# Turning the normalised activations: TensorE transposes or DMA transposes

## What was changed

The high and low float16 halves of `xn` are now made in token layout, from `xn` in SBUF, into two slots of `xn_part`, which lies in the part of `act32` that is free at that time. SyncE then turns each half with a DMA transpose, SBUF to SBUF, into `xn_t`: two for each tile, eight for each block, ahead of the last store of a block. TensorE's turns are gone, and `ffn_up` waits for the transposes. The loop of SyncE's stream is unrolled.

```diff
--- before.py
+++ after.py
@@ -126,6 +126,7 @@
         ids_raw = h1[0:TOK // P, 2, 0:P].bitcast(i32)
         ids_f = h1[0:TOK // P, 3, 0:P]
         squares = act32[:, 0, :, :]
+        xn_part = act32[:, 1, :, :].rearrange("p k t -> p (k t)").bitcast(f16).rearrange("p (s r c) -> p s r c", s=2, r=2)
         tmp_h = h_t[:, :, :, :].rearrange("p s k t -> p (s k t)").bitcast(f32).rearrange("p (s c) -> p s c", c=DM)
         proj_t = tmp_h[:, 0:4, :]
         gate_th = tmp_h[:, 4:6, :]
@@ -183,7 +184,7 @@
         veps_done = sem("veps_done")
         rstd_done = sem("rstd_done")
         xn_done = sem("xn_done")
-        xn_turned = sem("xn_turned")
+        xn_turned = [sem(f"xn_turned{s}") for s in range(2)]
         xn_hi_done = sem("xn_hi_done")
         xn_lo_done = sem("xn_lo_done")
         f1_ready = sem("f1_ready")
@@ -258,17 +259,27 @@
             sp.wait_ge(onehot_ready, 1)
             sp.dma_start(ids_bc[:, :], ids[BT:2 * BT].partition_broadcast(P)).then_inc(ids_loaded, 16)
 
-            def store(b):
+            def turn_xn(n):
+
                 for t in range(TT):
+                    for s, part_done in enumerate((xn_hi_done, xn_lo_done)):
+                        sp.wait_ge(part_done, TT * n + t + 1)
+                        sp.dma_start_transpose(out=xn_t[:, s, :, t * P:(t + 1) * P], in_=xn_part[:, s, t % 2, :]).then_inc(xn_turned[t % 2], 16)
+
+            def store(b, t0=0, t1=TT):
+                for t in range(t0, t1):
                     sp.wait_ge(out_done, TT * b + t + 1)
-                    sp.dma_start(out_rows[bass.ds(b * BT + t * P, P), :], out_sb[:, t % 2, :]).then_inc(out_slot_dma[t % 2], 16)
-
-            with sp.Fori(0, NB - 2) as b:
-
-                sp.wait_ge(onehot_ready, b + 2)
-                sp.dma_start(ids_bc[:, :], ids[bass.ds((b + 2) * BT, BT)].partition_broadcast(P)).then_inc(ids_loaded, 16)
-                store(b)
-            store(NB - 2)
+                    sp.dma_start(out_rows[b * BT + t * P:b * BT + (t + 1) * P, :], out_sb[:, t % 2, :]).then_inc(out_slot_dma[t % 2], 16)
+
+            turn_xn(0)
+            for b in range(NB - 1):
+                if b + 2 < NB:
+
+                    sp.wait_ge(onehot_ready, b + 2)
+                    sp.dma_start(ids_bc[:, :], ids[(b + 2) * BT:(b + 3) * BT].partition_broadcast(P)).then_inc(ids_loaded, 16)
+                store(b, 0, TT - 1)
+                turn_xn(b + 1)
+                store(b, TT - 1)
             store(NB - 1)
             for s in range(2):
                 sp.wait_ge(out_slot_dma[s], 16 * (1 + NB * TT // 2))
@@ -434,9 +445,11 @@
                 nc.scalar.activation(h_t[:, 0, c, :], z[:, c % 4, :, :].rearrange("p s t -> p (s t)"), ACT.Copy).then_inc(h_hi_done, 1)
 
             def xn_hi(n, t):
-                act.wait_ge(xn_turned, TT * n + t + 1)
-                nc.scalar.activation(xn_t[:, 0, :, t * P:(t + 1) * P], quarter[t % 2].rearrange("p (k v) -> p k v", k=KD),
-                                     ACT.Copy, scale=S_XN).then_inc(xn_hi_done, 1)
+                act.wait_ge(xn_done, TT * n + t + 1)
+                if t >= 2 or not isinstance(n, int):
+
+                    act.wait_ge(xn_turned[t % 2], 32 * (2 * n + t // 2))
+                nc.scalar.activation(xn_part[:, 0, t % 2, :], xn[:, t % 2, :], ACT.Copy, scale=S_XN).then_inc(xn_hi_done, 1)
 
             def quantise(b, p):
 
@@ -604,15 +617,14 @@
                 dve.wait_ge(rstd_done, TT * n + t + 1)
                 if t >= 2 or not isinstance(n, int):
 
-                    dve.wait_ge(xn_turned, TT * n + t - 1)
+                    dve.wait_ge(xn_lo_done, TT * n + t - 1)
                 nc.vector.tensor_scalar(xn[:, t % 2:t % 2 + 1, :], h1[:, bass.ds(slot + t, 1), :], mv[:, t, 0:1], rstd[:, t:t + 1],
                                         ALU.subtract, ALU.mult).then_inc(xn_done, 1)
 
             def xn_lo(n, t):
                 dve.wait_ge(xn_hi_done, TT * n + t + 1)
-                tile = slice(t * P, (t + 1) * P)
-                nc.vector.scalar_tensor_tensor(xn_t[:, 1, :, tile], quarter[t % 2].rearrange("p (k v) -> p k v", k=KD), S_XN,
-                                               xn_t[:, 0, :, tile], ALU.mult, ALU.subtract).then_inc(xn_lo_done, 1)
+                nc.vector.scalar_tensor_tensor(xn_part[:, 1, t % 2, :], xn[:, t % 2, :], S_XN, xn_part[:, 0, t % 2, :],
+                                               ALU.mult, ALU.subtract).then_inc(xn_lo_done, 1)
 
             def act_lo(b, p):
 
@@ -813,19 +825,13 @@
                     mm = mix(mix_bank[t % 2], t, k)
                 mm.then_inc(y_ready, 1)
 
-            def turn_xn(n, t):
-                pe.wait_ge(xn_done, TT * n + t + 1)
-                if t >= 2:
-
-                    pe.wait_ge(xn_lo_done, TT * n + t - 1)
-                turn(quarter[t % 2], xn[:, t % 2, :]).then_inc(xn_turned, 1)
-
             def ffn_up(b, f, low):
 
                 p, j = f // 2, f % 2
                 if f == 0:
 
-                    pe.wait_ge(xn_lo_done, TT * (b + 1))
+                    for s in range(2):
+                        pe.wait_ge(xn_turned[s], 64 * (b + 1))
                 if p >= 2 and j == 0:
 
                     pe.wait_ge(quant_done, NP * b + p - 1)
@@ -885,8 +891,6 @@
             mix_chunk(KI - 1)
 
             pe.wait_ge(unit_lo, UNITS - WOUT0)
-            for t in range(TT):
-                turn_xn(0, t)
             pe.wait_ge(low_known, 2)
 
             def blocks(low):
@@ -907,17 +911,11 @@
                             gather_gate(n, chunk_at[i - 1])
                     mix_tile(b, 0)
                     mix_tile(b, 1)
-                    turn_xn(n, 0)
                     mix_tile(b, 2)
-                    turn_xn(n, 1)
                     mix_tile(b, 3)
 
                     pe.wait_ge(h1_done, TT * n + 3)
-                    ffn_down(b, 3, low, 0, KF // 4)
-                    turn_xn(n, 2)
-                    ffn_down(b, 3, low, KF // 4, 3 * KF // 4)
-                    turn_xn(n, 3)
-                    ffn_down(b, 3, low, 3 * KF // 4, KF)
+                    ffn_down(b, 3, low)
                 last = NB - 1
                 for f in range(KF):
                     ffn_up(last, f, low)
```

## The computation

```python
h = rms_norm(rms_norm(emb_table[x]) @ proj_weight.T)      # per token id
xi, gate = split(layernorm(h) @ w_in.T)
h = h + (silu(causal_conv4(xi) + conv_b) * D * silu(gate)) @ w_out.T
xn = (h - mean(h)) / sqrt(var(h) + 1e-5)                  # layernorm, per token
a = gelu(round((xn @ W1.T) / 0.1) * 0.1)                  # clipped to 16 bits
out = h + a @ W2.T                                        # float32
```

## The kernel as it stood

| | |
|---|---|
| time, median of 2 runs | 1470.16 us (1469.96 to 1470.36) |
| profiled execution: time beside span | 1470.36 us, span 1470.4 us |
| TensorE matmuls busy | 1418.5 us, 96% |
| VectorE busy | 885.2 us, 60% |
| ScalarE busy | 702.5 us, 48% |
| GpSimd busy | 291.8 us, 20% |
| mean granted TensorE clock | 0.989 |
| DMA, mean over the span | 37 GB/s |

### Profiler output for the unedited kernel

One profiled execution on the slowest core, in us unless ns is written; L12 is line 12 of the kernel. 1 busy time (PEld: TensorE's weight loads), 2 busy tenths in 40 slices (PEclk: granted clock), 3 DMA queues, 4 the chain that ended last, 5 costly groups with the idle time before them and its releaser, 6 DMA issues.

```text
span 1470.4 us, 18826 instructions
## 1 busy us (share of the span) xinstructions
PE 1418.5 (96%) x6689; PEld 667.0 (45%) x6689; DVE 885.2 (60%) x1240; ACT 702.5 (48%) x941; POOL 291.8 (20%) x338
## 2 busy tenths in 40 slices
PE   7875999999999999999999999999999999999999
PEld 4542444444444444444444444444444444444444
DVE  0883847575574857557484765748475674847531
ACT  4773618163461817346181734618173552717242
POOL 0221213122121312122031212203121220312100
PEclk9997999999999999999999999999999999999999
DMA  8500100010000001010000101000010100001000
GB/s 279 200 30 16 33 26 29 21 43 21 28 30 21 29 21 43 21 32 25 21 29 21 43 21 37 20 21 29 21 43 21 42 15 21 29 21 36 21 8 29
DMA packets 27312, 55.07 MB, mean 37 GB/s; under 512 B 4704, under 2 KB 4768, under 8 KB 27296
## 3 DMA queue, kind: packets, MB, share of 16 engines
q1 hardware_dynamic: 22176, 38.07, 7.5%
q0 software_dynamic: 5120, 16.78, 3.7%
HBM read 37.80 MB, written 17.04 MB: 37 GB/s over the span
## 4 chain that ended last, share of the span: by engine, by line
PE 76%; DVE 10%; ACT 7%; issue 6%; DMA 1%; POOL 0%; DVEq 0%; ACTq 0%; SPq 0%; POOLq 0%
PE py L849 30%; PE py L796 22%; PE pf L836 14%; DVE z L579 4%; PE pf L692 3%; DVE a_t L620 3%; PE pg L790 3%; PE px L780 2%; ACT quant L447 2%; ACT act L458 2%; DVE z L586 2%; DVE z L589 1%; ACT z L417 1%; ACT th L425 1%; DMA a_t<-n_L_tok_proj_weight_dram 1%
## 5 line engine op out<-in xcount | busy, mean ns | idle before, releaser
L836 PE MATMUL pf<-xn_t,w1t 128*128 128x512 f16 x2048 | 470.9, 380 | 7.1 <-issue 7.1
L849 PE MATMUL py<-w2t,a_t 128*128 128x512 f16 x2048 | 466.7, 379 | 0.0
L579 DVE SCALAR_TENSOR_TENSOR z<-px,cw,z 128x510 f32<-128x510 f32 (+2 forms) x384 | 286.5, 746 | 102.2 <-ACT z L417 93.2
L796 PE MATMUL py<-wot,h_t 128*128 128x512 f16 x1488 | 330.0, 379 | 0.0
L836 PEld LDWEIGHTS pf<-xn_t,w1t 128*128 128x128 f16 x2048 | 200.8, 98 | 250.1 <-issue 9.7
L849 PEld LDWEIGHTS py<-w2t,a_t 128*128 128x128 f16 x2048 | 200.2, 98 | 235.1
L301 POOL TENSOR_TENSOR h_t<-z,h_t 128x512 f16<-128x512 f32 x128 | 163.9, 1280 | 710.4 <-ACT h_t L434 710.0
L438 ACT ACTIVATE xn_t<-pf 128x512 f16<-128x512 f32 x64 | 38.2, 597 | 426.8 <-PE pf L692 426.8
L796 PEld LDWEIGHTS py<-wot,h_t 128*128 128x128 f16 x1488 | 144.1, 98 | 170.6 <-issue 6.8
L620 DVE TENSOR_TENSOR a_t<-act,a_t 128x1024 f16<-128x1024 f32 x128 | 184.3, 1440 | 56.8 <-ACT act L458 56.8
L417 ACT ACTIVATE z<-px,cb,cw 128x512 f32<-128x512 f32 x128 | 98.6, 771 | 106.0 <-PE px L780 106.0
(11 more groups left out here) (92 smaller groups left out, 606.1 us busy)
## 6 DMA issues: line engine op xcount, KB each, us to landing
out_dram<-out_sb SPq DMA_DIRECT2D x64, 256.0 KB, 2.0
a_t<-in_L_ffn_W_dram SPq DMA_DIRECT2D x8, 1024.0 KB, 5.6
a_t<-in_L_attn_w_in_dram SPq DMA_DIRECT2D x4, 1024.0 KB, 10.9
ids_bc<-in_x_dram SPq DMA_DIRECT2D x16, 256.0 KB, 3.4
a_t<-in_L_attn_w_out_dram SPq DMA_DIRECT2D x2, 1024.0 KB, 5.2
a_t<-n_L_tok_proj_weight_dram SPq DMA_DIRECT2D x1, 1024.0 KB, 8.2
resid<-tok_rows,ids_blk POOLq DMA_INDIRECT x64, 3.6
quant<-in_L_attn_D_dram SPq DMA_DIRECT2D x1, 512.0 KB, 10.5
```

The costliest lines, as they stand in the source:

```text
L579: nc.vector.scalar_tensor_tensor(zc[:, :, j:T], px[:, :, 0:T - j], cw[:, c, last_tap - j:TAPS - j], zc[:, :, j:T], ALU.mult, ALU.add).then ...
L796: mm = nc.tensor.matmul(bank[:, :], h_t[:, s, k, t * P:(t + 1) * P], wot[:, w, k, :], start=(k == 0 and s == w), stop=(k == KI - 1 and s = ...
L836: mm = nc.tensor.matmul(pf[p % 2][:, j, :], w1t[:, w, k, cols], xn_t[:, s, k, :], start=(k == 0 and w == s), stop=(k == KD - 1 and (w, s) ...
L849: mm = nc.tensor.matmul(py[t % 2][:, :], a_t[:, s, k, tile], w2t[:, w, k, :], start=(k == 0 and s == w), stop=(k == KF - 1 and (s, w) == p ...
```

## Forecast, written ahead of the run

TensorE was taken to bound the kernel where the change acts. The late landing outweighed the block's saving by 0.4 to 0.9 us, 6 to 13 us over 15 blocks, about 7 on top of 1470: 1477 us, range 1449 to 1525.

## Timing with the edit

The kernel now needs 1.7% more time.

The changed kernel takes 1497.17 us (2 runs, 1497.01 to 1497.34) against 1470.16 us: ratio 1.0173, 95% interval 1.0154 to 1.0192. It is slower by 27.0 us, within 2%. In the two kept traces the span grows from 1470.4 to 1494.8 us, by 24.4 us. The other 2.6 us are not in these traces: in fourteen other executions of the kernel before the span is 2.2 us shorter than the time (1467.9 us beside 1470.1), as in the changed kernel (1494.8 beside 1497.0), and only the kept trace of the kernel before has a span as long as its time. In which stretch it is the longer one is not known.

A forecast was written before the change was run, and what follows sets the result against it.

The forecast's parts named there:

- Saved on TensorE: Four steps of 0.43 us for normalised tiles leave TensorE in each of 15 repeated blocks: 26 us.
- The first block, about 1 us saved: The first block's turns lie beside other start-up waits, so removing them is worth only about 1 us.
- From the last tile to the landing: At a block's end, low half ready about 5.0 us into the last down projection, its transpose landing 4.0 to 4.5 later.
- Lost for each block, 0.4 to 0.9 us: Net loss at each block's end from the last tile's late transpose: 6 to 13 us over 15 blocks.
- The way to the other side: Transposes take 3 us or more of queue each; last two or all eight waited for: 1515 us; over 2% slower 0.27.

## Afterwards

### Why the prediction was off, point by point

The change takes the transposes of the normalised tiles off TensorE and gives them to DMA transposes; it was predicted at 1477 us (1449 to 1525) and took 1497.17 us, against 1470.16 before.

**The main cause.** At the end of each of the 15 repeated blocks TensorE stands still for 2.33 us, waiting for the second of the last tile's two DMA transposes, and behind 8 of the 15 waits its granted clock falls from 2.4 to 1.2 GHz for 3.41 us. The wait, less the turns that it replaced, is 0.75 us a block (86.20 us against 85.45), 11 us; the falls are 8 x 1.68 = 13 us. Together they make up the 24.4 us between the spans of the two kept traces (1470.4 and 1494.8 us). Three runs show it. With ten matmuls of no use put into the gap, and the transposes landing as late as ever, the clock did not fall and the kernel took 1483.06 us. With the last tile alone turned on TensorE again, neither the wait nor the falls were there, and it took 1449.53 us. With the high half's products ahead of the low half's, the gap was 1.01 us, there was no fall, and it took 1462.9 us.

**Saved on TensorE: right.** Four steps of 0.43 us a block, 26 us in all, were predicted to go. In the run with the last tile back on TensorE, three of the four are gone and no wait is left: a block lasted 84.17 us, 1.28 less than 85.45 (3 x 0.43 = 1.29).

**The first block, about 1 us saved: not seen.** The first up projection began at 127.68 us against 127.75. It waited for the start-up's own transposes; with the last tile alone back on TensorE it began at 125.12.

**From the last tile to the landing: the number right, in part by luck.** The low half was predicted to be ready 5.0 us behind the start of the last down projection and was so at 4.95. From there to the landing 4.0 to 4.5 us were estimated, and it took 4.34: 1.78 us of waiting for SyncE's queue and 2.56 us from the start of its own issue to the landing. The estimate put one transpose ahead of it, the high half's, issued 0.7 us earlier. In the trace there were two. The high half could itself be issued only 1.2 us after it was ready, behind the low half of the third tile, which VectorE makes only behind the last tile's `xn`. From the same rows, with the queue free for the high half, I estimate 3.2 us to the landing (0.6 us until the high half's issue of 1.26 us is over, and 2.56 us), so the estimate came true by a wait that it did not name. An order in which VectorE makes the third tile's low half before the last tile's statistics was not run; by these rows it should shorten each gap by about 1.2 us. A transpose holds SyncE's queue for 1.19 to 1.27 us in a repeated block, where the last store of the same block in the kernel before held it for 0.33:

```profile
729.32 0.33 SPq L264 DMA_DIRECT2D out_dram<-out_sb  x1
```

The Trainium skill, "VectorE: DVE Perf Modes", The three transpose paths, gives 390 ns for a 128x128 transpose in bf16 on TensorE and 1309 ns by DMA. The order is the same here: 0.43 us of TensorE's time for four such squares in float32, against 2.5 us from issue to landing for four in float16. "Advanced Engine Details and Errata" in the Trainium skill, X-Bar Transpose (TRN2), says that these DMAs are as fast as regular ones. For one tile at the end of a chain the trace does not agree: 2.5 us from issue to landing for 128 KB against 2.0 for the store's 256 KB, and an issue about four times as long.

**Lost for each block, 0.4 to 0.9 us: right where the clock holds, and the step that failed where it does not.** The measured 0.75 us lies in that range; over 15 blocks it is 11 us, while the forecast of 1477 us had taken about 7. But the prediction counted idle time of TensorE as costing what it is long: "0.4 to 0.9 us lost a block, 6 to 13 us over 15". It had no term for the clock. The kernel before has no such gap in its repeated blocks, and no fall in them either. In the kernel before, with no DMA transpose at all, gaps made on purpose at the same place, by idle copies on ScalarE that the up projection had to wait for, showed the term by itself: 1.64 us of idle time gave no fall in 15 blocks (1493.46 us), 2.16 us gave 8 (1515.76 us), 2.68 us gave 5 (1516.99 us). With the measured wait and that term the sum is 1470 + 11 + 13 = 1494.5 us; the 2.6 us up to the 1497.17 measured are not explained.

**The way to the other side: did not come.** Transposes that hold their queue for 3 us each, with all eight waited for, were the slow case. They hold it 1.2 us, and none of the first three tiles' was waited for by TensorE itself, though the third tile's low half kept the last two back. With only the first three tiles' left, blocks were as short as the three saved steps make them (84.17 us).

**Still open.** Whether the six earlier transposes would be free in every order was seen in one order only. What decides which of 15 equal gaps is followed by a fall is open. So are the 2.6 us by which the time grew more than the span of the kept traces, and the start-up: with the 1.64 us gaps and no transpose the first up projection began 6 us earlier than in the kernel before.

### What to carry to other kernels

When work is moved from the bounding engine to a queue, ask for each piece how much work of that engine lies between its input and its first reader: 3.2 us between the third tile's low half and its reader hid that transpose when it found the queue free (it landed 2.4 us after the half was ready), 2 us behind the last tile's low half did not, and the best of these kernels (1449.53 us) moves three tiles and leaves the fourth. A gap of TensorE has two prices, its length and the clock behind it; here 2.33 us of idle time cost 1.68 us more in every second block, so a gap should be cut to a length that was seen to be harmless (1.64 us here), or filled. Look also at what stands ahead in the queue: 1.78 of the 4.34 us to the landing were a wait for two other transposes, one of them late only by the order of VectorE's work. Where two transfers in one queue feed the same reader, let the reader begin with the first: that alone took 34 us off (1497.2 to 1462.9).

### What was not expected of the hardware

- The clock fell behind single gaps of 2.16 and 2.33 us in a stream that was otherwise full, for 3.41 us each time, and in no one of 15 repeated blocks with gaps of 1.64, 1.01 or 0.17 us. The longest gap tried, 2.68 us, brought fewer falls (5 of 15) than 2.16 us did (8 of 15).
- Matmuls without any use made the kernel faster by 14.1 us, as they kept TensorE busy while it waited.
- 128 transposes of 128 KB came with 69,632 more packets on the hardware queue (91,808 against 22,176), 544 each, and the mean DMA traffic went from 37 to 48 GB/s, without a visible delay of the landing of gathers or stores (3.6 and 2.0 us in both kernels). The store that was issued right behind the last transpose of a block held SyncE's queue for 0.58 us, and for 0.33 in the kernel before.
